# First loads paced and ordered by use, and the products of the first batches reordered, in a two-layer graph network

**Profiler page.** The page is one execution under the profiler, slowest core; times in us unless marked ns, Lnnn a source line. Parts: engine busy times, 40 slices in busy tenths (PEclk is TensorE's granted clock), DMA queues, the critical chain, the costliest instruction groups (busy, mean ns, idle before and its releaser), DMA issues. The chain is left out here.

```text
span 323.7 us, 8008 instructions
## 1 busy us (share of the span) xinstructions
PE 310.2 (96%) x2533; PEld 306.4 (95%) x2533; DVE 259.5 (80%) x813; ACT 198.3 (61%) x425; POOL 203.4 (63%) x226
## 2 busy tenths in 40 slices
PE   8699999999999999999999999999999999999990
PEld 7699999999999999999999999999999999999980
DVE  2476878888987787798778779977877998788795
ACT  3466566666576666666666666766666676665741
POOL 3616556667667666775676677567667766665542
PEclk9799999999999999999999999999999999999997
DMA  6500102110121210111121101112110111200003
GB/s 152 204 34 0 35 3 65 67 34 34 65 67 66 68 65 32 33 65 65 65 65 65 39 25 65 65 65 65 65 52 27 51 65 65 65 34 32 34 20 110
DMA packets 10576, 18.56 MB, mean 57 GB/s; under 512 B 1152, under 2 KB 2176, under 8 KB 10560
## 3 DMA queue, kind: packets, MB, share of 16 engines
q1 hardware_dynamic: 10192, 17.83, 16.2%
q0 software_dynamic: 80, 0.26, 0.8%
q10 hardware_dynamic: 288, 0.26, 0.2%
HBM read 9.96 MB, written 8.39 MB: 57 GB/s over the span
## 5 line engine op out<-in xcount | busy, mean ns | idle before, releaser
L812 POOL TENSOR_TENSOR x_l<-x_in,x_h 128x512 fp32r<-128x512 f32 x32 | 41.7, 1302 | 76.1 <-ACT x_h L416 76.1
L640 DVE CUSTOM_DVE_ANT_0 ssq_diag<-ps_ssq,ident 128x128 f32<-128x128 f32 x64 | 16.0, 288 | 39.6 <-PE ps_ssq L311 39.6
L818 POOL TENSOR_TENSOR xb<-x_in,bias_in 128x512 f32<-128x512 f32 x32 | 41.3, 1290 | 8.5 <-DMA bias_in<-in_L_gnn_bias_dram 3.8
L436 ACT ACTIVATE x<-r,shift,rstd 128x256 f32<-128x256 f32 x64 | 35.0, 595 | 18.5 <-DVE shift L607 17.5
L835 POOL TENSOR_TENSOR s_l<-s,s_h 128x512 fp32r<-128x512 f32 x31 | 40.3, 1299 | 9.2 <-ACT s_h L463 7.0
L828 POOL TENSOR_SCALAR x<-r,rstd,shift 128x256 f32<-128x256 f32 x62 | 34.7, 569 | 6.2 <-DVE shift L677 6.1
L451 ACT CAST gT_h<-ps_g 128x512 fp32r<-128x512 f32 x32 | 18.8, 587 | 30.2 <-PE ps_g L232 30.2
L463 ACT CAST s_h<-s 128x512 fp32r<-128x512 f32 x32 | 19.9, 621 | 26.0 <-DVE s L634 26.0
L849 POOL TENSOR_TENSOR fold_l<-fold,fold_h 128x256 fp32r<-128x256 f32 x31 | 22.9, 737 | 16.1 <-ACT fold_h L476 16.1
L422 ACT CAST yT_h<-ps_y 128x512 fp32r<-128x512 f32 x32 | 18.7, 585 | 20.7 <-PE ps_y L232 20.5
L224 PE MATMUL ps_rel<-gT_h,x1T_h 128*128 128x256 f32 x128 | 28.2, 302 | 0.0
(11 more groups left out here) (106 smaller groups left out, 1019.8 us busy)
## 6 DMA issues: line engine op xcount, KB each, us to landing
x_in<-in_x_dram SPq DMA_DIRECT2D x32, 256.0 KB, 2.6
out_dram<-x SPq DMA_DIRECT2D x31, 256.0 KB, 2.0
w_in<-in_L_gnn_weight_dram SPq DMA_DIRECT2D x1, 256.0 KB, 3.4
bias_in<-in_L_gnn_bias_dram POOLq DMA_DIRECT2D x1, 256.0 KB, 8.4
wv_in<-in_L_gnn_Wv_dram SPq DMA_DIRECT2D x1, 256.0 KB, 8.6
wq_in<-in_L_gnn_Wq_dram SPq DMA_DIRECT2D x1, 256.0 KB, 8.1
wk_in<-in_L_gnn_Wk_dram SPq DMA_DIRECT2D x1, 256.0 KB, 9.0
adj_in<-in_adj_dram ACTq DMA_DIRECT2D x1, 128.0 KB, 2.4
```

The lines of the kernel that those rows point to most:

```text
L436: last = nc.scalar.activation(x1[b.slot][:, t], r[b.slot][:, t], ACT.Identity, bias=shift1[b.slot][:, t:t + 1], scale=rstd1[b.slot][:, t:t ...
L812: nc.gpsimd.tensor_tensor(x_l[b.slot][:], x_in[b.slot][:], x_h[b.slot][:].bitcast(F32), ALU.subtract).then_inc(x_l_ready, 1)
L818: nc.gpsimd.tensor_tensor(xb[b.slot][:], x_in[b.slot][:], bias_in[:], ALU.add).then_inc(xb_ready, 1)
```

**Timings so far.**

| what | value |
|---|---|
| time, median of 3 runs | 326.13 us |
| profiled execution, its own time | 325.53 us |
| its span in the profile | 323.7 us |
| TensorE matmul busy | 310.2 us (96%) |
| VectorE, ScalarE, GpSimd busy | 259.5, 198.3, 203.4 us |
| granted TensorE clock, mean | 0.988 |
| transposes of the adjacency begin | 4.36 us |
| first product y(0) begins | 6.18 us |
| wait of the transposes of x1(0) for x1(0), at 19.44 us | 0.2 us |
| a product at full clock, y(2), from its start to the next product's | 19.85 to 21.37 us |
| third step's y(3) begins | 31.87 us |
| adjacency load, issue to landing (its two halves) | 2.4 and 2.7 us |
| Wv, Wq, Wk and bias loads, issue to landing | 8.6, 8.1, 9.0 and 8.4 us |

**Computes.**

```python
def layernorm(x):                       # over the last axis, eps = 1e-5
    return (x - mean(x)) / sqrt(var(x) + 1e-5)

y   = einsum('nm,bmd->bnd', adj, x)
h   = einsum('bnd,do->bno', y, weight) + bias
x1  = layernorm(x + h)
q   = einsum('bnd,ed->bne', x1, Wq)
k   = einsum('bnd,ed->bne', x1, Wk)
v   = einsum('bnd,ed->bne', x1, Wv)
rel = adj.T * einsum('bnd,bmd->bnm', q, k)
rel = rel / norm(rel, axis=2)
out = layernorm(x1 + einsum('bnm,bmd->bnd', rel, v))
```

**Patch.**

- SyncE asks for the loads in another order: adj, x(0), x(1), w; then, each behind a wait for an earlier one to land, x(2) and bias, Wq, Wk, Wv. The bias tile holds one row of 256 values a partition instead of two and is broadcast when it is added.
- The matmuls on a tile of ones ahead of the first product go from 14 to 10 before the transposes of the adjacency, and from 3 to 2 behind them.
- y(1) is made in the bank `ps_rel`, so y(0) and y(1) need not wait for one another. Four of the first products are ordered by term (all high times high first) instead of by half.
- The order of TensorE's first products goes from y0, WvT, h0, y1, a, h1, x1T(0), y2, g0, v0, x1T(1), rel0, h2, ... to y0, y1, h0, y2, h1, a, WvT, x1T(0), h2, g0, v0, x1T(1), y3, rel0, g1, ...; ScalarE's, VectorE's and GpSimd's lists are reordered to match, the high part of x(0) is made on VectorE and the low part of x(1) too.
- Without a batch i-4, VectorE's step takes the low parts of y and x1T ahead of `pick_sums`.

The diff, changed lines only:

```diff
-WARM, WARM_ON = 14, 3
+WARM, WARM_ON = 10, 2
...
-        bias_in = sb("bias_in", [P, T, D])
+        bias_in = sb("bias_in", [P, 1, D])
...
+        def y_bank(b):
+            return ps_rel if b.fixed and b.b == 1 else ps_y
...
+            load_x(batch(1))
...
-            load_x(batch(1))
+            sp.wait_ge(x_loaded[0], 16)
+            load_x(batch(2))
+            sp.dma_start(bias_in[:, 0], bias.partition_broadcast(P)).then_inc(bias_loaded, 16)
+            sp.wait_ge(x_loaded[1], 16)
+            sp.dma_start(wq_in[:], wq.rearrange("(p c) d -> p c d", c=C)).then_inc(wqk_loaded, 16)
+            sp.wait_ge(w_loaded, 16)
+            sp.dma_start(wk_in[:], wk.rearrange("(p c) d -> p c d", c=C)).then_inc(wqk_loaded, 16)
+            sp.wait_ge(x_loaded[2], 16)
...
-            sp.dma_start(wq_in[:], wq.rearrange("(p c) d -> p c d", c=C)).then_inc(wqk_loaded, 16)
-            sp.dma_start(wk_in[:], wk.rearrange("(p c) d -> p c d", c=C)).then_inc(wqk_loaded, 16)
-            for i in range(2, 5):
+            for i in range(3, 5):
...
+            def product_by_terms(result, *terms):
+                for k, (stat, mov, await_term) in enumerate(terms):
+                    if await_term:
+                        await_term()
+                    for j in range(2):
+                        for c in range(2):
+                            last = nc.tensor.matmul(result[:, j], stat[:, c, j * P:(j + 1) * P], mov[:, c],
+                                                    start=(k == j == c == 0), stop=(k == 2 and j == c == 1))
+                return last
...
-                if b.bank_reused:
-                    pe.wait_ge(yT_l_ready, b.b)
+                pe.wait_ge(yT_l_ready, b.b)
...
-                if b.first:
-                    pe.wait_ge(adjT_h_ready, 1)
...
-                        await_mov_lo=(lambda: pe.wait_ge(adjT_l_ready, 1)) if b.first else None,
...
-                if b.first:
-                    pe.wait_ge(w_l_ready, 1)
...
+                else:
+                    pe.wait_ge(yT_l_ready, 2)
...
-            def step(b0, b1, b2, b3):
-                y_product(b0)
-                sum_squares(b3)
+            def step(b0, b1, b2, b3, y_made=False):
+                if not y_made:
+                    y_product(b0)
+                    sum_squares(b3)
...
+                if y_made:
+                    sum_squares(b3)
...
-            y_product(batch(0))
+            pe.wait_ge(x_h_ready, 1)
+            pe.wait_ge(adjT_h_ready, 1)
+            product_by_terms(ps_y, (x_h[0], adjT_h, None),
+                             (x_h[0], adjT_l, lambda: pe.wait_ge(adjT_l_ready, 1)),
+                             (x_l[0], adjT_h, lambda: pe.wait_ge(x_l_ready, 1))).then_inc(y_done, 1)
+            pe.wait_ge(x_h_ready, 2)
+            product_by_terms(ps_rel, (x_h[1], adjT_h, None), (x_h[1], adjT_l, None),
+                             (x_l[1], adjT_h, lambda: pe.wait_ge(x_l_ready, 2))).then_inc(y_done, 1)
+            pe.wait_ge(w_h_ready, 1)
+            pe.wait_ge(yT_h_ready, 1)
+            product_by_terms(ps_h, (yT_h[0], w_h, None),
+                             (yT_l[0], w_h, lambda: pe.wait_ge(yT_l_ready, 1)),
+                             (yT_h[0], w_l, lambda: pe.wait_ge(w_l_ready, 1))).then_inc(h_done, 1)
+            pe.wait_ge(yT_l_ready, 1)
+            pe.wait_ge(x_h_ready, 3)
+            product_by_terms(ps_y, (x_h[2], adjT_h, None), (x_h[2], adjT_l, None),
+                             (x_l[2], adjT_h, lambda: pe.wait_ge(x_l_ready, 3))).then_inc(y_done, 1)
+            h_product(batch(1))
+            pe.wait_ge(wqk_h_ready, 2)
+            product_by_terms(ps_g, (wq_h, wk_h, None), (wq_l, wk_h, lambda: pe.wait_ge(wqk_l_ready, 1)),
+                             (wq_h, wk_l, lambda: pe.wait_ge(wqk_l_ready, 2))).then_inc(a_done, 1)
...
-            h_product(batch(0))
-            y_product(batch(1))
-            pe.wait_ge(wqk_l_ready, 2)
-            product(ps_g, wq_h, wq_l, wk_h, wk_l).then_inc(a_done, 1)
-            h_product(batch(1))
...
-            y_product(batch(2))
+            h_product(batch(2))
...
+            y_product(batch(3))
...
-            h_product(batch(2))
...
-            for i in range(3, LOOP_FIRST):
+            step(*(batch(3 - lag) for lag in range(4)), y_made=True)
+            for i in range(4, LOOP_FIRST):
...
-                nc.scalar.copy(yT_h[b.slot][:], ps_y[:]).then_inc(yT_h_ready, 1)
+                nc.scalar.copy(yT_h[b.slot][:], y_bank(b)[:]).then_inc(yT_h_ready, 1)
...
-            x_hi(batch(0))
...
+            act.wait_ge(x_h_ready, 1)
+            x_hi(batch(1))
+            y_hi(batch(0))
...
-            y_hi(batch(0))
-            x_hi(batch(1))
+            x_hi(batch(2))
+            y_hi(batch(1))
...
+            y_hi(batch(2))
+            std_1(batch(0))
+            layernorm_1(batch(0))
+            act.wait_ge(a_done, 1)
+            nc.scalar.copy(a_h[:], ps_g[:]).then_inc(a_h_ready, 1)
+            x1T_hi(batch(0))
...
-            x_hi(batch(2))
-            y_hi(batch(1))
-            std_1(batch(0))
-            act.wait_ge(a_done, 1)
-            nc.scalar.copy(a_h[:], ps_g[:]).then_inc(a_h_ready, 1)
-            layernorm_1(batch(0))
-            x1T_hi(batch(0))
+            x_hi(batch(3))
...
-            y_hi(batch(2))
...
+            std_1(batch(2))
+            x1T_hi(batch(1))
+            layernorm_1(batch(2))
...
-            x1T_hi(batch(1))
-            x_hi(batch(3))
...
-            std_1(batch(2))
...
-            layernorm_1(batch(2))
...
-                lo_part(yT_l[b.slot], ps_y, yT_h[b.slot]).then_inc(yT_l_ready, 1)
+                lo_part(yT_l[b.slot], y_bank(b), yT_h[b.slot]).then_inc(yT_l_ready, 1)
...
-                pick_sums(b3)
-                if b4:
+                    pick_sums(b3)
...
-                y_lo(b0)
-                x1T_lo(b1)
+                    y_lo(b0)
+                    x1T_lo(b1)
+                else:
+                    y_lo(b0)
+                    x1T_lo(b1)
+                    pick_sums(b3)
...
+            dve.wait_ge(x_loaded[0], 16)
+            nc.vector.tensor_copy(x_h[0][:], x_in[0][:]).then_inc(x_h_ready, 1)
...
+            dve.wait_ge(x_h_ready, 2)
+            dve.wait_ge(x_l_ready, 1)
+            lo_part(x_l[1], x_in[1], x_h[1]).then_inc(x_l_ready, 1)
+            y_lo(batch(0))
+            dve.wait_ge(w_h_ready, 1)
+            lo_part(w_l, w_in, w_h).then_inc(w_l_ready, 1)
+            y_lo(batch(1))
...
-            dve.wait_ge(w_h_ready, 1)
-            lo_part(w_l, w_in, w_h).then_inc(w_l_ready, 1)
-            y_lo(batch(0))
+            residual_1(batch(0))
+            statistics_1(batch(0))
...
-            residual_1(batch(0))
-            statistics_1(batch(0))
...
-            y_lo(batch(1))
+            y_lo(batch(2))
...
+            residual_1(batch(1))
+            statistics_1(batch(1))
+            dve.wait_ge(a_h_ready, 1)
+            lo_part(a_l, ps_g, a_h).then_inc(a_l_ready, 1)
+            x1T_lo(batch(0))
...
-            dve.wait_ge(a_h_ready, 1)
-            lo_part(a_l, ps_g, a_h).then_inc(a_l_ready, 1)
-            residual_1(batch(1))
-            statistics_1(batch(1))
-            x1T_lo(batch(0))
...
-            y_lo(batch(2))
-            g_lo(batch(0))
-            v_lo(batch(0))
-            x1T_lo(batch(1))
-            dve.wait_ge(adj_w_ready, 1)
-            weigh(batch(0))
...
+            g_lo(batch(0))
+            x1T_lo(batch(1))
+            scale_and_shift_1(batch(2))
+            v_lo(batch(0))
+            dve.wait_ge(adj_w_ready, 1)
+            weigh(batch(0))
...
-            scale_and_shift_1(batch(2))
...
-                nc.gpsimd.tensor_tensor(xb[b.slot][:], x_in[b.slot][:], bias_in[:], ALU.add).then_inc(xb_ready, 1)
+                nc.gpsimd.tensor_tensor(xb[b.slot][:], x_in[b.slot][:], bias_in[:].to_broadcast([P, T, D]),
+                                        ALU.add).then_inc(xb_ready, 1)
...
-            pool.dma_start(bias_in[:], bias.partition_broadcast(P).rearrange("p (a d) -> p a d", a=1)
-                           .to_broadcast([P, T, D])).then_inc(bias_loaded, 16)
...
-            for i in range(1, 3):
-                x_lo(batch(i))
-                add_bias(batch(i))
+            pool.wait_ge(x_l_ready, 2)
+            x_lo(batch(2))
+            add_bias(batch(1))
+            add_bias(batch(2))
...
```

**Effect.** New time over old: 0.9896, so faster.

The changed kernel takes 323.38 us (median of 4, 323.20 to 323.42), the kernel before 326.43 us beside it (325.89 to 327.12): ratio 0.9896, 95% interval 0.9868 to 0.9924, faster by about 3 us. The profiled executions stand at spans of 323.7 and 321.5 us. Two profiled executions therefore show less of a gain than the medians do.

A forecast was written before the change was run, and what follows sets the result against it. TensorE was taken to bound the kernel, almost gapless after the start, where it idles and runs slowly. Gains of about 5.3 us, 5.3 - 1.3 + 0.2 - 0.6 = 3.6, gave 326.1 - 3.6 = 322.5 us, range 321.2 to 324.4.

The forecast's parts named there:

- The wait of 3.1 us for Wv vanishes: TensorE's 3.1 us wait ahead of the Wv transposes should vanish with Wv loaded last and used behind the first products.
- one that pacing might bring late: Slower case: adjacency late behind ten warming matmuls, clock not raised, Wq, Wk and bias late; about 6 us waits, 328 us.
- The full clock instead of 0.79 saves 1.5 us: TensorE, 8 to 16 us: without the idle stretch before it, full granted clock instead of 0.79, saving 1.5 us.
- The earlier y(0) gives 0.7 us: First y product, at 6.18 us before, starts earlier with four warming matmuls fewer and the adjacency in time: 0.7 us.
- x1(0) comes near 15.9 us, a new wait of 1.3 us: Splits of Wq, Wk, y(2) precede VectorE's first layernorm; TensorE, done near 14.6 us, waits 1.3 us, replacing a 0.2 us wait.
- 0.6 us for v_l and s_l of the first batches: VectorE and ScalarE hand v_l and s_l of the first batches late to a TensorE running ahead: 0.6 us lost.
- The dense remainder carries the gain to the end unchanged: Behind the start TensorE works almost without a gap, so the net 3.6 us reaches the end unchanged.
- The sum of 3.6 us: Net gain over the whole kernel: 5.3 - 1.3 + 0.2 - 0.6 = 3.6 us.

**Why the prediction was right in its time, and wrong in its cause.**

The main cause of the measured outcome is the bias load. Before, it writes 256 KB, the same 1 KB row twice into each of 128 partitions. From 4 to 9 us its packets take 49.1% of the time of the DMA engines for 0.25 MB, all other loads 28.7% for 0.46 MB, and all together move 140 GB/s. Halved, and still asked for by GpSimd, its packets take 13.9% and all loads move 255 GB/s; asked for by SyncE, 277. With the tile halved and nothing else changed the kernel took 324.14 us (ratio 0.9898); with the load also moved to SyncE 324.13 us (0.9895); the whole change gives 0.9896. With everything in the loads new except this, it was slower than the kernel before (1.0042). The new order of products under the old loads was slower too (1.0029); under the new loads it makes no difference (with it 0.9896, without it 0.9901). The prediction gave the gain to the new order of loads and products, so that its time came out close is in good part luck.

Point by point:

- *The wait of 3.1 us for Wv vanishes because Wv is loaded last and used behind the first products.* It vanished, but that reordering was not needed for the gain: with the new loads under the old products the wait is still 2.1 us, and as much time is gained (323.93 us, ratio 0.9901). This is the step that failed: the prediction speaks of the bias load only as one that pacing might bring late, and not as the load that slows the others.
- *The full clock instead of 0.79 saves 1.5 us, since the standstill is gone.* The clock was 1.00, and the size is right: with the new loads under the old products the same work of TensorE, from the transposes of Wv to those of x1(0), took 6.64 us at a granted clock of 1.00 and 8.12 us before. The reason given does not hold as a rule: with 18 matmuls filled in ahead of the wait and 1.9 us of standstill behind them the clock fell, with the bias load alone halved and 1.9 us it fell (0.79 from 8 to 16 us), with the new loads and 2.1 us it did not.
- *The earlier y(0) gives 0.7 us.* It began 0.8 us earlier (5.38 us). An early start alone is not enough. Two kernels both had GpSimd's bias additions held back until VectorE had split Wq and Wk. One began y(0) at 5.74 us but ran its first products at half pace until 9.9 us; the other, with the 14 and 3 warming matmuls of the kernel before, began y(0) at 6.17 us and was at full pace from 7.16 us on (four matmuls every 0.48 us). The first had r(0) at 12.20 us and x1(0)'s transposes at 17.44, the second 11.60 and 16.83: the 0.6 us by which r(0) is later reach x1(0), and the later start of y(0) did no harm. No run moves y(0) alone, so what its 0.8 us are worth in the changed kernel stays open.
- *x1(0) comes near 15.9 us, a new wait of 1.3 us.* The mechanism was right: VectorE holds the first layernorm. The transposes start about 1.1 us later than they could. But all of it is later, 17.4 us, because the splits of Wq and Wk, which the prediction had in the way but did not price by themselves, took 1.63 and 1.78 us beside GpSimd's bias additions. With these held back they took 0.68 us each, and with the old warming put back as well the span fell by 0.7 us to 320.8 us.
- *0.6 us for v_l and s_l of the first batches.* Near. By starts of neighbouring matmuls, o(0) lost 0.5 us to s_l and v(2) 0.3 us to v_l:

```profile
35.95 0.30 PEld L235 LDWEIGHTS ps_v<-wvT_h,x1T_h 128*128 128x128 f32 x2 [0.33 <-DVE v_l L613]
```

- *The dense remainder carries the gain to the end unchanged.* In part. Two waits that the sum does not have stand ahead of x1(0): the low part of y(2) lost 0.9 us to x_l (GpSimd waits for the bias until 8.89 us) and `a` 0.5 us to wk_l. Behind them TensorE still waits 0.9 us for x1(0), so they are not added to the loss. Behind x1(0) the new order has one product of 1.4 us less to make, and still takes 304.1 us against 304.3: 1.2 us went back there, 0.8 of it to s_l and v_l.

The sum of 3.6 us against 3.05 measured (2.2 between the two profiled spans) is thus a near hit in which the gains were put on the wrong part. Not settled: why the packets of the doubled load take so much of the engines' time (each of its 128 partitions reads the same 1 KB in memory), and what decides the fall of the clock.

The Trainium skill, *DMA: Bandwidth & Descriptors*, "Issuing engines are not separate DMA queues", says that transfers started by different engines run on the same 16 DMA engines and interleave. The runs agree: moving the halved bias load from GpSimd to SyncE left the time as it was (ratios 0.9898 and 0.9895).

**What to carry to other kernels.**

Before reordering work around a late load, look at the rate of all loads in that stretch: here a busy share of 0.78 at 140 GB/s, against 255 to 277 with one load changed, was the sign that something in flight was slow for its size, and the shares by queue named it. Try a small constant that is replicated by its load at half the size; here that gave the whole gain. Split a change that reorders both loads and products into its parts when you time it; here three statements, in a diff of 178 changed lines, held all of the gain. When work is moved earlier on TensorE, follow the first layernorm or like chain on the other engines, and price each operation as it runs beside its new neighbours.

**What the runs showed of the hardware.**

- VectorE's subtraction of two SBUF tiles (128x512) takes 0.68 us alone and 1.63 and 1.78 us while GpSimd adds; with one input in PSUM it stays at 0.68 us beside a working GpSimd (r(0) at 10.54 us, GpSimd at work from 10.30 on). The Trainium skill, *SBUF — State Buffer*, "SBUF: two separate sides", says that VectorE with two SBUF inputs and a GpSimd instruction that reads SBUF take one port pair in turns, for a whole instruction each; the trace agrees: the split of Wk, begun at 13.48 us, ends at 15.26, 0.55 us after GpSimd's additions end at 14.71.
- Halving one load of 256 KB (a 1 KB row replicated over 128 partitions) raised the rate of all loads from 4 to 9 us from 140 to 255 GB/s, and the share of the DMA engines' time that its own packets took fell from 49.1% to 13.9%.
- TensorE's matmuls came at half pace to about 9.9 us when the adjacency came 0.2 us late behind 10 warming matmuls (four every 0.85 us instead of 0.48); in the changed kernel's own profile four of y(0)'s already start within 0.64 us, and the next within 0.58. The granted clock reads 1.00 in both, so at the start of a kernel the pace of the matmuls has to be read from their starts.
- The same work of TensorE took 8.12 and 8.15 us where the granted clock averaged 0.79 from 8 to 16 us, and 6.64 us where it was 1.00.
